# Two chunks of the attended sum in f16 parts for batches 1 to 14, with squares and the experts' load moved

## The edit

Chunks 4 and 5 are both done in parts, for batches 1 to 14 in place of 3 to 14, in the late order 6, 7, 4, 5. ScalarE rounds chunk 5 after its last exponentials of the turn, and VectorE makes its remainder after the output's split. ScalarE squares the attended sum behind the second relus, in place of ahead of them, and VectorE adds those squares up behind the whole of the first layer's split, in place of in the middle of it. GpSimd sends for the experts' rows ahead of its mask copies. The buffer of the parts has two places.

```diff
-SPLIT_CHUNK = 4
-FIRST_SPLIT = 3
+SPLIT_CHUNKS = (4, 5)
+FIRST_SPLIT = 1
...
-        probs_part = at("probs_part", [P, 2, T], F16, 28 * T)
+        probs_part = at("probs_part", [P, 2, 2, T], F16, 24 * T)
...
             pool.wait_ge(s_load["mask"], 16)
+            pool.dma_start(staging[:, 0:E], experts).then_inc(s_load["table"], 16)
             pool.wait_ge(s_gw, 1)
...
             pool.wait_ge(s_load["rows"], 16)
-            pool.dma_start(staging[:, 0:E], experts).then_inc(s_load["table"], 16)
...
-            LATE = (5, 6, 7, SPLIT_CHUNK)
+            LATE = (6, 7) + SPLIT_CHUNKS
...
-                wait(pe, s_p_lo, i - FIRST_SPLIT + 1)
+                place = SPLIT_CHUNKS.index(c)
+                wait(pe, s_p_lo[place], i - FIRST_SPLIT + 1)
...
-                context(i - 1, 1 - q, (4, 5))
+                late = LATE if i == 2 else tuple(sorted(LATE))
+                context(i - 1, 1 - q, late[0:2])
                 scores(i, q, 0)
-                context(i - 1, 1 - q, (6, 7))
+                context(i - 1, 1 - q, late[2:4])
...
+                if has(-3):
+                    relus2(i - 3, 1 - q, (ps_a, ps_b))
                 if has(-1):
                     square(n2, ysq, i - 1)
-                if has(-3):
-                    relus2(i - 3, 1 - q, (ps_a, ps_b))
                 if has(0):
                     exps(i, q, 2)
-                if has(0) and in_parts(i, SPLIT_CHUNK):
-                    probs_high(i)
+                if has(0) and in_parts(i, SPLIT_CHUNKS[0]):
+                    probs_high(i, 0)
                 if has(-3):
                     add_bo(i - 3, ps_c[:, :])
                 if has(0):
                     exps(i, q, 3)
+                if has(0) and in_parts(i, SPLIT_CHUNKS[1]):
+                    probs_high(i, 1)
...
-                if has(-1):
-                    squares(1, n2, i - 1, ysq)
                 if has(-2):
                     high1(i - 2, 2, 2)
                     low1(i - 2, 2, 2)
+                if has(-1):
+                    squares(1, n2, i - 1, ysq)
...
-                if has(0) and in_parts(i, SPLIT_CHUNK):
-                    probs_low(i)
+                if has(0) and in_parts(i, SPLIT_CHUNKS[0]):
+                    probs_low(i, 0)
                 if has(-3):
                     split_y(i - 3)
+                if has(0) and in_parts(i, SPLIT_CHUNKS[1]):
+                    probs_low(i, 1)
```

## What the kernel has to compute

```python
h = tok_mlp(spectral(x))                     # (16, 1024, 64)
n = layernorm(h)
w = softmax(einsum('bnd,bmd->bnm', n, n) / 8)
h = h + einsum('bnm,bmd->bnd', w, n)         # the attended sum
z = relu(layernorm(h) @ Wi.T + bi)           # hidden width 128
for l in range(2):                           # route: one expert per 256 tokens
    z = relu(z @ Ws[l] + bs[l] + z @ Wr[l, e].T + br[l, e] + z)
h = h + z @ Wo.T + bo
```

## Where the time went without the edit

| | |
|---|---|
| median of 3 runs | 335.73 us (335.35 to 335.8) |
| profiled execution, its time | 334.98 us, span 333.2 us |
| TensorE matmul busy | 325.0 us (98%) |
| ScalarE busy | 274.1 us (82%) |
| VectorE busy | 263.0 us (79%) |
| GpSimd busy | 165.6 us (50%) |
| chain that ended last | TensorE 90% |

### One profiled run, no edit

How to read it: one execution, slowest core, us unless ns; L and a number is a source line. 1 busy time by engine, 2 the same in 40 slices (tenths; PEclk the granted TensorE clock), 3 DMA queues, 4 the chain that set the end, 5 groups by cost and what they waited for, 6 DMA issues and landing times.

```text
span 333.2 us, 7128 instructions
## 1 busy us (share of the span) xinstructions
PE 325.0 (98%) x2147; PEld 138.2 (41%) x2147; DVE 263.0 (79%) x472; ACT 274.1 (82%) x524; POOL 165.6 (50%) x164
## 2 busy tenths in 40 slices
PE   6999999999999999999999999999999999999995
PEld 2433432333434344444434444434443434343553
DVE  6899897766687888978878797978787896868663
ACT  2668876778898989898989989898989898987972
POOL 7104220364556574747373837384756566534410
PEclk9999999999999999999999999999999999999999
DMA  2700410224343635354445453534555453633313
GB/s 58 271 26 1 95 34 0 61 68 96 96 68 90 130 82 114 82 124 94 111 94 126 94 122 86 131 85 120 124 127 129 111 138 105 145 91 81 65 32 94
DMA packets 77556, 31.66 MB, mean 95 GB/s; under 512 B 66822, under 2 KB 75272, under 8 KB 77400
## 3 DMA queue, kind: packets, MB, share of 16 engines
q1 hardware_dynamic: 75476, 28.62, 37.2%
q0 software_dynamic: 320, 2.38, 2.0%
q10 hardware_dynamic: 1732, 0.33, 0.5%
HBM read 2.68 MB, written 4.46 MB: 21 GB/s over the span
## 4 chain that ended last, share of the span: by engine, by line
PE 90%; DVE 3%; issue 3%; DMA 1%; ACT 1%; SPq 0%; POOL 0%; ACTq 0%
PE ps_o L727 32%; PE ps_s L643 26%; PE ps_a L768 3%; PE ps_bc L803 3%; PE ps_bc L748 3%; PE ps_o L737 2%; PE ps_a L786 2%; PE ps_bc L789 2%; PE ps_a L789 2%; PE ps_bc L786 2%; PE ps_a L787 2%; PE ps_bc L787 2%; PE ps_bc L661 2%; PE ps_o L652 1%; PE ps_a L652 1%
## 5 line engine op out<-in xcount | busy, mean ns | idle before, releaser
L998 ACT ACTIVATE probs<-ps_s 128x1024 f32<-128x1024 f32 x128 | 130.7, 1040 | 9.7 <-PE ps_s L643 7.6
L727 PE MATMUL ps_o<-probs,xn 128*64 128x512 f32 x464 | 107.7, 600 | 0.0
L643 PE MATMUL ps_s<-lo_hi,hi_lo 64*128 64x512 f16 x256 | 76.7, 378 | 0.2 <-issue 0.2
L643 PE MATMUL ps_s<-hi_lo,lo_hi 64*128 64x512 f16 x256 | 75.8, 378 | 0.0
L546 POOL TENSOR_TENSOR lnstat<-lnstat,minus_half 128x8 f32<-128x8 f32 x31 | 60.4, 1948 | 2.4
L727 PEld LDWEIGHTS ps_o<-probs,xn 128*64 128x64 f32 x464 | 30.0, 136 | 59.8 <-issue 55.0
L643 PE MATMUL ps_s<-lo_hi 64*128 64x512 f16 x128 | 48.1, 376 | 0.0
L643 PE MATMUL ps_s<-hi_lo 64*128 64x512 f16 x128 | 48.1, 376 | 0.0
L1336 DVE SCALAR_TENSOR_TENSOR h_lo<-h,h_hi 128x512 f16<-128x512 f32 x56 | 40.4, 722 | 5.8
L578 POOL TENSOR_TENSOR h_all<-h_all,y_turned 128x512 f32<-128x512 f32 (+1 forms) x13 | 16.0, 1234 | 48.9 <-DMA y_turned<-y_part 48.9
L552 POOL TENSOR_TENSOR hl<-yn,hl 128x512 f16<-128x512 f32 x15 | 28.4, 1895 | 21.4 <-DVE hl L1319 21.4
(11 more groups left out here) (209 smaller groups left out, 641.9 us busy)
## 6 DMA issues: line engine op xcount, KB each, us to landing
wsel<-table SPq DMA_DIRECT2D x56, 129.0 KB, 2.0
lo_hi<-hi_lo SPq DMA_DIRECT2D x32, 128.0 KB, 2.4
out_h<-y_out SPq DMA_DIRECT2D x15, 256.0 KB, 2.8
stage<-in_experts POOLq DMA_DIRECT2D x1, 2064.0 KB, 7.8
wide<-stage SPq DMA_DIRECT2D x8, 129.0 KB, 2.0
hi_lo<-hl SPq DMA_TRANSPOSE x16, 3.1
yn_t<-hl SPq DMA_TRANSPOSE x15, 3.1
y_turned<-y_part SPq DMA_TRANSPOSE x13, 3.3
```

The lines of the kernel that those rows point to most:

```text
L643: m = pe.matmul(ps_s[:, c % 2, f * HALF:(f + 1) * HALF], keys[f][:, c * P:(c + 1) * P], queries[f][:, f * HALF:(f + 1) * HALF], start=(n = ...
L727: m = pe.matmul(ps_o[f * D:(f + 1) * D, :], xn[:, q, c * D:(c + 1) * D], probs[:, c, f * HALF:(f + 1) * HALF], start=(c == 0), stop=last)
L998: act.activation(probs[:, c, :], ps_s[:, c % 2, :], ACT.Exp, scale=float(D) ** -0.5, accum_out=denom[:, q, c:c + 1]).then_inc(s_exp, 1)
```

## Measured

Run time went up by 3.8%.

| | before | after |
|---|---|---|
| median | 335.44 us (6 runs, 335.18 to 335.8) | 348.01 us (6 runs, 347.17 to 349.04) |
| ratio to before | | 1.0376 (95%: 1.0365 to 1.0388) |
| span of the profiled execution | 333.2 us | 345.9 us |
| TensorE / VectorE / ScalarE busy | 98% / 79% / 82% | 94% / 86% / 84% |
| ten turns, third to thirteenth transpose of normalised rows | 174.70 us | 187.15 us |

A forecast was written before the change was run, and what follows sets the result against it. The prediction took TensorE to bound the kernel in the loop: 335.7 us, less 2.3 us kept of a 3.5 us saving, less 0.1 us for the earlier load, gives about 333.3 us, between 331.9 and 335.0.

The forecast's parts named there:

- TensorE's saving: TensorE in the loop: 16 more chunks done in parts, 0.22 us each, take 3.5 us off the path setting the end.
- One conversion of 1.06 us more a turn: ScalarE: the extra conversion, put at 1.12 us per chunk, just about fits into 1.25 us idle before copying the attended sum.
- The ring: VectorE from one normalisation to the next: grows to about 17.1 us, near TensorE's shortened turn of 17.2 us.
- The unfavourable case of the forecast: Both rings grow 0.3 us a turn and pass TensorE's turn, costing 12 x 0.1 us: about 337 us; slower had chance 0.10.
- The second ring: Transposes, weight selection, GpSimd's root, normalisation: 16.92 us, up to 18.1; TensorE's wait on it leaves 2.3 of 3.5 us.
- The earlier load: Sending for the experts' rows earlier may end VectorE's 1.07 us wait for the shared row; 0.1 us counted.

## Afterwards

### Why the prediction was wrong

The main cause, outright: the change adds a second f16 remainder of 1.22 us a turn to VectorE and moves the sum of the attended squares behind the whole of the first layer's split, and so lengthens a ring between VectorE and GpSimd, a path of work from one sum of the squares to the next, to 18.72 us a turn, where TensorE had set 17.47 us. Some 1.8 us of it are two VectorE roundings a turn that the longer path brings under additions of GpSimd. Ten such turns are 12.45 us longer, of 12.57 us measured. With the remainder of chunk 5 and its product left out, the kernel took 334.07 us in place of 348.01; with both remainders kept and one of those GpSimd additions cut short, it took 338.82 us.

- **TensorE's saving was right in size.** The forecast was 0.22 us for a chunk done in parts. In the changed kernel two parted chunks and the switch behind them take 1.40 us (87.61 to 89.01), with an estimated 0.1 us for the switch off 0.65 us each, against 0.88 us whole. With the squares put back, GpSimd's addition of the mean cut to one column and the result's transpose issued sooner, the kernel took 335.14 us; where TensorE held the chain there, its turn was 17.17 us, as forecast. But in the changed kernel it stopped being the limit; its share of the chain fell from 90% to 24%, and in the loop it waited for VectorE's remainder up to 1.6 us at a time.
- **ScalarE was judged right.** One conversion of 1.06 us more a turn was to fit into its idle time. It did: with that conversion kept, and VectorE's remainder and TensorE's product with it left out, the loss was gone.
- **The ring was named, but mis-sized, and this is the step that failed.** The forecast said that VectorE's ring would become about 17.1 us and stay within TensorE's shortened 17.2 us. The forecast doesn't write out the terms of that 17.1 us, but it comes to about the ring with each rounding of h at the 0.42 us it has alone; it has nothing for what two of them take under GpSimd's additions. In the changed kernel two of four in a turn begin under such an addition and take 1.27 and 1.39 us: 0.85 + 0.97 = 1.82 us more. One turn of the ring measured 18.88 us, and without these 1.82 us it would be 17.06. It is the new remainder that moves them there: without it, in the same order, the roundings' mean was 425 ns, against 706. With GpSimd's addition of the mean cut to one column, their mean fell to 420 ns and the kernel took 338.82 us, 9.19 us less. The unfavourable case of the forecast, 337 us, had this ring pass TensorE, but by VectorE's work alone, without the collision, and by 0.1 us a turn beyond the old turn where 1.25 us came. The trace before already showed such a collision in every turn. VectorE's rounding of the output, from f32 to f16 over 128x512 as well, begins under a GpSimd subtraction and takes 1.38 us, ending 0.28 us behind it:

```profile
204.12 2.07 POOL L552 TENSOR_TENSOR hl<-yn,hl 128x512 f16<-128x512 f32 x1 [1.54 <-DVE hl L1319]
...
205.09 1.38 DVE L1357 TENSOR_SCALAR y_part<-y_t 128x512 f16<-128x512 f32 x1
```

- **The two causes need each other.** The later squares alone, in the kernel before, cost 0.47 us (335.88 against 335.41 us). With the squares back in the middle of the split but both remainders kept, the kernel took 340.66 us: the second half of the split, 2.1 us of VectorE, left the ring. The roundings of h still collided, with a mean of 679 ns. The pieces (7.35, 9.19, 13.94 us) don't add up, because each only lowers this ring to the next limit; in all three the SyncE queue has 14 to 19% of the chain, against 3% in the changed kernel.
- **The second ring was expected to eat 1.2 of 3.5 us, and would have eaten more.** It runs through SyncE's transposes, four weight selections, and GpSimd. With squares back and the mean on one column, so that VectorE's ring was off the chain, it held the turn at 17.71 us, above the old 17.47, and the kernel at 338.63 us; with the result's transpose also issued ahead of three of the four selections, the kernel took 335.14 us. It is longer than the 16.92 us that I took from one turn before: GpSimd's two steps of the root take 0.38 and 2.16 us at 203.47 us of the kernel with the squares put back, against 0.20 and 1.84 us at 200.46 us before. That busier VectorE is what lengthens them is only read from the traces, not tried by itself.
- **The earlier load gave at first more than the 0.1 us forecast, and kept none of it.** VectorE's wait of 1.07 us for the shared row is gone, its first use of that row starting at 13.35 us in place of 14.57, and TensorE is 0.94 us ahead at the first transpose of an attended sum (59.14 against 60.08 us). At the same place a turn later it is behind (74.54 against 74.39 us), as TensorE waits 0.69 us for weights that VectorE scales behind both remainders of batch 1. No run had the earlier load by itself.

The Trainium skill, "SBUF — State Buffer", section "Who interferes with whom", states a rule for such collisions: GpSimd's ports are VectorE's second pair, and a VectorE operation in a mode that uses both pairs, as a scalar operation like this rounding can, is blocked for the whole of a GpSimd instruction that came first. The trace agrees for the additions over 128x512: the roundings end 0.28 and 0.30 us behind them. It doesn't for GpSimd's root over 128x8, which the profile shows for 2.11 us: a rounding in the midst of it took 0.41 us. There the measurement decides; whether the root holds the ports for less than the time shown stays open. Which mode the rounding runs in no run here shows.

TensorE's wait for the remainders mostly follows from the ring: between 80 and 300 us its weight loads waited 12.1 us for them in the changed kernel, and 1.2 us in the one that took 335.14 us, which makes both remainders as well. What stays open: how much that wait costs beside the ring, and whether the saving of 3.5 us can be had with both rings short, since no run had both below 17.2 us in every turn.

### What to carry to other kernels

Work given to an engine with idle time is not free when that engine is part of a ring from turn to turn: add up the whole ring, from an operation to the same one a turn later through every engine it passes, and compare it with the turn of the busiest engine. Take for each VectorE operation in that sum its duration beside the GpSimd work it will then meet, and not its shortest one. Moving a producer behind independent work can cost little as long as its ring has room (0.47 us in all here), and costs in every turn once it has none: putting the squares back took a turn from 18.72 to 17.86 us.

### What the runs showed of the hardware that was not expected

- A rounding of 128x512 from f32 to f16 on VectorE takes 0.41 us alone and 1.27 to 1.39 us if it begins just after a GpSimd addition of 1.26 to 1.32 us. Such a rounding of the output takes 1.38 us under GpSimd's subtraction in the kernel before. The same operation came by at 0.41 us under GpSimd's root.
- A shorter GpSimd operation can free more than the collision with itself: with the mean on one column the other addition's collisions vanished too, and with the squares put back and the result's transpose issued sooner as well they came back, without any change to that addition (1.39 us at 196.71 us).
- The same root over 128x8 took from 1.64 to 2.25 us on GpSimd. In the changed kernel it takes 1.65 us at one place of the turn (190.45 us) and 2.11 us at another (196.03 us).
